# q and k of two consecutive batches projected together in a graph-attention layer

## What was changed

q and k are projected for a pair of batches (1 and 2, 3 and 4, ..., 29 and 30) with 512 moving columns. A unit is one 128-column chunk of q or of k for both batches; it fills a PSUM bank. A pair has six units, and a slot does three of them: the first three two slots ahead of the pair's first batch, the other three one slot ahead; slot 0 does all six of the first pair. Batch 0 (ahead of the slots) and batch 31 (one chunk in slot 29, two in slot 30) are projected alone with 256 columns. The high and low parts of x are now kept for two pairs, and x is loaded and split four batches ahead (batch s+4 in slot s). A unit is copied from PSUM by one operation of 512 columns instead of two of 256. qk_hi and qk_lo have twelve places of 256 columns instead of six. To make room, the mask has one buffer instead of two, and the second buffer of the transposed blocks and both of the result y lie in the memory of the raw weights. All slots are written out; there is no loop. The core of the diff:

```diff
-LOOP = (4, 28)
+
+
+UNITS = 3
...
-        w_raw = {k: sb(f"w{k}_raw", [P, C, H]) for k in "qkvf"}
+
+
+        opened = sb("opened", [P, 4 * C * H])
+        w_raw = {k: opened[:, i * C * H:(i + 1) * C * H].rearrange("p (c n) -> p c n", c=C)
+                 for i, k in enumerate("qkvf")}
...
-        xT_hi = pair("xT_hi", [P, C, T], F32R)
-        xT_lo = pair("xT_lo", [P, C, T], F32R)
+
+        xT_hi = pair("xT_hi", [P, C, 2, T], F32R)
+        xT_lo = pair("xT_lo", [P, C, 2, T], F32R)
...
-        mask = pair("mask", [P, J, T])
-
-
-
-        qk = sb("qk", [P, C, 2, T])
-        qk_hi, qk_lo = sb("qk_hi", [P, C, 2, T], F32R), sb("qk_lo", [P, C, 2, T], F32R)
+        mask = sb("mask", [P, J, T])
+
+
+
+        qk = sb("qk", [P, UNITS, 2 * T])
+
+        qk_hi = sb("qk_hi", [P, 4 * UNITS, T], F32R)
+        qk_lo = sb("qk_lo", [P, 4 * UNITS, T], F32R)
...
+        BLOCKS = J * HEADS * T
+        blocks = [sb("blocks0", [P, J, QUADS, HEADS, J, BLOCK]), opened[:, 0:BLOCKS].rearrange(
+            "p (k r h j b) -> p k r h j b", k=J, r=QUADS, h=HEADS, j=J)]
...
-        y = pair("y", [P, J, H])
+        late_hi, late_lo = qk_hi[:, UNITS:2 * UNITS], qk_lo[:, UNITS:2 * UNITS]
+        y = [opened[:, BLOCKS + i * J * H:BLOCKS + (i + 1) * J * H].rearrange("p (j d) -> p j d", j=J)
+             for i in range(2)]
...
-        def qk_bank(c, par):
-            return score_bank(QK_HEAD[c], 1 - par)
+        def qk_bank(i, s):
+
+            return score_bank(QK_HEAD[i], s % 2)
+
+        def pair_of(n):
+            return (n + 1) // 2, (n + 1) % 2
+
+        def x_of(pieces, n):
+            m, b = pair_of(n)
+            return pieces[m % 2][:, :, b]
+
+        def qk_place(i, h, n):
+
+
+            m, b = pair_of(n)
+            return UNITS * (2 * h + b if m % 2 == 0 else 2 * b + h) + i
+
+        def unit_places(i, h, m):
+
+            a, b = qk_place(i, h, 2 * m - 1), qk_place(i, h, 2 * m)
+            return slice(a, b + 1, b - a)
+
+        def qk_count(h, m):
+
+            return 2 * m + h
+
+        def units_of(s):
+
+            if s == 0:
+                return [(0, 1), (1, 1)]
+            return [(0, (s + 3) // 2) if s % 2 else (1, (s + 2) // 2)] if s < B - 3 else []
+
+        def chunks_of(s):
+
+            return {B - 3: (0,), B - 2: (1, 2)}.get(s, ())
+
+        def counted(s, i):
+
+            return 1 if s < 0 else min(s + 3, B - 1 + (s == B - 2 or i in chunks_of(s)))
+
+        def chunk_places(c, n):
+
+            a, b = [qk_place((2 * c + e) % UNITS, (2 * c + e) // UNITS, n) for e in range(2)]
+            return slice(a, b + 1, b - a)
+
+        def staged(i):
+            return qk[:, i].rearrange("p (u t) -> p u t", t=T)
...
-        def run(engine, slot):
-            for s in range(LOOP[0]):
-                slot(s, s % 2, s + 1)
...
-                if has(s + 3):
-                    load_xT(s + 3, 1 - par)
+                if has(s + 5):
+                    load_xT(s + 5, 1 - par)
...
+                if i == 0:
+                    pe.wait_ge(x_lo_done, 2 * m + 1)
+                unit = UNITS * h + i
+                kind, cols = "qk"[unit % 2], slice(unit // 2 * P, (unit // 2 + 1) * P)
+                hi, lo = xT_hi[m % 2], xT_lo[m % 2]
+                product3(qk_bank(i, s)[:],
+                         lambda c: (w_hi[kind][:, c, cols], hi[:, c]),
+                         lambda c: (w_lo[kind][:, c, cols], hi[:, c]),
+                         lambda c: (w_hi[kind][:, c, cols], lo[:, c])).then_inc(qk_mm[i], 1)
...
-                wait(pe, qk_done[c], s + 1)
+                if s in (0, B - 1):
+                    pe.wait_ge(qk_done[c], 1 if s == 0 else B)
+                else:
+                    for unit in (2 * c, 2 * c + 1):
+                        pe.wait_ge(qk_done[unit % UNITS], qk_count(unit // UNITS, pair_of(s)[0]))
+
                 if c < 2:
-                    wait(pe, qk_out_done[c + 1], s + 1)
-                elif not isinstance(s, int) or s > 0:
+                    for i in ((0, 1), (2,))[c]:
+                        pe.wait_ge(qk_out_done[i], counted(s - 1, i))
+                elif s > 0:
                     for j in range(J):
                         wait(pe, v_done[j], s + 1)
+                places = chunk_places(c, s)
+                q, kk = places.start, places.stop - 1
                 for j in range(J):
                     cols = slice(j * P, (j + 1) * P)
                     for i, (a, b) in enumerate([(qk_hi, qk_hi), (qk_lo, qk_hi), (qk_hi, qk_lo)]):
                         for e in range(2):
                             rows = slice(e * D, (e + 1) * D)
                             last = pe.matmul(score_bank(2 * c + e, par)[:, j * T:(j + 1) * T],
-                                             a[rows, c, 0, cols], b[rows, c, 1, :], start=(i == 0), stop=(i == 2))
+                                             a[rows, q, cols], b[rows, kk], start=(i == 0), stop=(i == 2))
...
+                for h, m in units_of(s):
+                    for i in range(UNITS):
+                        project_unit(s, h, m, i)
+                for c in chunks_of(s):
+                    project_last(s, c)
...
+            def unit_out(s, h, m, i):
+                act.wait_ge(qk_mm[i], qk_count(h, m))
+                act.wait_ge(qk_done[i], qk_count(h, m) - 1)
+                unit = UNITS * h + i
+                act.activation(qk[:, i], qk_bank(i, s)[:], ACT.Identity, bias=bcol[:, unit % 2, unit // 2:unit // 2 + 1]
+                               ).then_inc(qk_out_done[i], 1)
+
+            def unit_high(s, h, m, i):
+
+                act.wait_ge(qk_out_done[i], qk_count(h, m))
+                act.wait_ge(s_mm[HEADS - 2], s + 1)
+                act.wait_ge(s_mm[HEADS - 1], s + 1)
+                act.copy(qk_hi[:, unit_places(i, h, m)], staged(i)).then_inc(qk_hi_done[i], 1)
...
-                    qk_out(0, c, 0)
-                    qk_high(0, c)
-                x_high(1, 1)
+                    out_chunk(c, 0, -1)
+                    high_chunk(c, 0, -1)
+                x_high(1)
 
                 for h in range(4):
+                    if h == 2:
+                        x_high(2)
                     exps(0, h)
                 copy_v(0, 0, 0)
-                exps(0, 4)
-                exps(0, 5)
+
+                for i in range(UNITS):
+                    unit_out(0, 0, 1, i)
+                    unit_high(0, 0, 1, i)
+                    if i < 2:
+                        exps(0, 4 + i)
                 copy_v(0, 1, 0)
-                for c in range(C):
-                    qk_out(1, c, 1)
-                    qk_high(1, c)
-                    if c == 0:
-                        x_high(2, 0)
-                for j in range(J):
-                    copy_v(1, j, 1)
+                for i in range(UNITS):
+                    unit_out(0, 1, 1, i)
+                    unit_high(0, 1, 1, i)
+                x_high(3)
+                copy_v(1, 0, 1)
+                x_high(4)
+                copy_v(1, 1, 1)
...
-                    x_high(s + 2, par)
+                if has(s + 4):
+                    x_high(s + 4)
                 if has(s):
                     for h in range(3, HEADS):
                         exps(s, h)
+                for h, m in units_of(s):
+                    for i in range(UNITS):
+                        unit_out(s, h, m, i)
+                        unit_high(s, h, m, i)
+                for c in chunks_of(s):
+                    out_chunk(c, B - 1, s)
+                    high_chunk(c, B - 1, s)
...
+            def unit_low(h, m, i):
+
+                pool.wait_ge(qk_hi_done[i], qk_count(h, m))
+                at = unit_places(i, h, m)
+                pool.tensor_tensor(qk_lo[:, at], staged(i), qk_hi[:, at].bitcast(F32), ALU.subtract
+                                   ).then_inc(qk_done[i], 1)
...
+                        if s == 0 and h == 2:
+                            x_low(2)
+                        if s == 0 and h > 3:
+                            unit_low(0, 1, h - 4)
                         divide(s, h)
-
-                first = isinstance(s, int) and s == 0
-                if has(s + 2) and not first:
-                    x_low(s + 2, par)
+                if s == 0:
+                    unit_low(0, 1, 2)
+                if has(s + 4) and s > 0:
+                    x_low(s + 4)
                 if has(s - 2):
                     for j in range(J):
                         inv_std(s - 2, j)
-                if has(s + 1):
-                    for c in range(C):
-                        qk_low(s + 1, c)
-                if first:
-                    x_low(s + 2, par)
+                for h, m in units_of(s):
+                    for i in range(UNITS):
+                        if s > 0 or h > 0:
+                            unit_low(h, m, i)
+                for c in chunks_of(s):
+                    last_low(c)
+                if s == 0:
+                    x_low(3)
+                    x_low(4)
```

(138 more changed lines are left out.)

5 lines of the change are left out of this document (1 added, 4 removed).

## What the kernel has to compute

```python
q, k, v = heads(x @ Wq + bq), heads(x @ Wk + bk), heads(x @ Wv + bv)
scores = einsum('bhqd,bhkd->bhqk', q, k) / sqrt(64)
probs = softmax(scores + where(adj, 0.0, -9e15)[:, None], axis=-1)
ctx = einsum('bhqk,bhkd->bhqd', probs, v)      # back to (32, 256, 384)
out = layernorm(x + (ctx @ Wf + bf), axis=-1)  # eps 1e-5, no scale or shift
```

## Baseline

| | us |
|---|---|
| time, median of 3 | 593.18 |
| the profiled execution | 592.59 |
| its span | 590.4 |
| TensorE busy (PE) | 580.8 (98%) |
| weight loads busy (PEld) | 535.3 (91%) |
| VectorE busy (DVE) | 462.8 (78%) |
| ScalarE busy (ACT) | 423.4 (72%) |
| GpSimd busy (POOL) | 472.8 (80%) |

### Profiler output for the unedited kernel

One profiled execution on the slowest core, in us unless ns is written; L12 is line 12 of the kernel. 1 busy time (PEld: TensorE's weight loads), 2 busy tenths in 40 slices (PEclk: granted clock), 3 DMA queues, 4 the chain that ended last, 5 costly groups with the idle time before them and its releaser, 6 DMA issues.

```text
span 590.4 us, 15275 instructions
## 1 busy us (share of the span) xinstructions
PE 580.8 (98%) x4843; PEld 535.3 (91%) x4843; DVE 462.8 (78%) x1607; ACT 423.4 (72%) x1261; POOL 472.8 (80%) x419
## 2 busy tenths in 40 slices
PE   9999999999999999999999999999999999999995
PEld 8989999999999999999999999999999999999974
DVE  6669777788777798777797777887777887777976
ACT  6887786677786677776677776677866777866780
POOL 0799788888788987888878888887888878889682
PEclk9999999999999999999999999999999999999998
DMA  8346466565555575555665555665656655565662
GB/s 253 89 124 157 118 165 160 160 177 145 147 160 158 159 181 138 152 158 159 163 162 152 153 159 158 171 147 151 161 159 159 179 140 151 151 168 135 170 177 80
DMA packets 69975, 91.56 MB, mean 155 GB/s; under 512 B 10304, under 2 KB 65856, under 8 KB 69952
## 3 DMA queue, kind: packets, MB, share of 16 engines
q1 hardware_dynamic: 69952, 91.27, 58.6%
HBM read 29.89 MB, written 12.58 MB: 72 GB/s over the span
## 4 chain that ended last, share of the span: by engine, by line
PE 97%; DVE 1%; POOL 1%; issue 0%; ACT 0%; POOLq 0%; DVEq 0%
PE bank_s L285 53%; PE bank_c L285 16%; PE bank_c L346 14%; PE bank_s L329 12%; PE bank_s L366 1%; PE bank_s L425 0%; PE bank_c L432 0%; PE bank_s L432 0%; POOL xT_lo L793 0%; DVE stats L662 0%; DVE y L657 0%; DVE probs L626 0%; POOL qk_lo L821 0%; POOL rstd L815 0%; DVE ctx_lo L638 0%
## 5 line engine op out<-in xcount | busy, mean ns | idle before, releaser
L809 POOL TENSOR_TENSOR probs<-probs,inv 128x512 f32<-128x512 f32 x192 | 197.9, 1040 | 88.1 <-DVE inv L633 85.0
L626 DVE CUSTOM_DVE_ANT_0 probs<-bank_s,mask 128x256 f32<-128x256 f32 x384 | 141.5, 419 | 99.9 <-PE bank_s L329 99.9
L486 ACT ACTIVATE probs<-probs,least 128x256 f32<-128x256 f32 x384 | 190.7, 515 | 1.0 <-DVE least L626 0.8
L821 POOL TENSOR_TENSOR qk_lo<-qk,qk_hi 128x512 fp32r<-128x512 f32 x93 | 122.8, 1344 | 4.2 <-ACT qk_hi L512 4.1
L646 DVE STREAM_TRANSPOSE blocks<-probs 128x512 f32<-128x512 f32 x186 | 124.5, 693 | 0.0
L503 ACT ACTIVATE qk<-bank_s,bcol 128x256 f32<-128x256 f32 x96 | 45.7, 476 | 105.8 <-PE bank_s L285 105.7
L346 PE MATMUL bank_c<-probsT,v 128*64 128x256 f32 x720 | 84.3, 383 | 0.0
L285 PE MATMUL bank_s<-xT_lo,wk_hi 128*128 128x256 f32 x288 | 80.5, 280 | 0.0
L285 PE MATMUL bank_s<-xT_hi,wk_hi 128*128 128x256 f32 x288 | 80.5, 279 | 0.0
L285 PE MATMUL bank_s<-xT_lo,wq_hi 128*128 128x256 f32 x288 | 80.4, 280 | 0.0
L285 PE MATMUL bank_s<-xT_hi,wk_lo 128*128 128x256 f32 x288 | 80.4, 279 | 0.0
(11 more groups left out here) (83 smaller groups left out, 1441.5 us busy)
## 6 DMA issues: line engine op xcount, KB each, us to landing
probsT<-blocks SPq DMA_DIRECT2D x480, 96.0 KB, 2.1
xT_raw<-xT_dram SPq DMA_DIRECT2D x32, 384.0 KB, 3.1
resid<-x_dram SPq DMA_DIRECT2D x32, 384.0 KB, 4.6
out_dram<-y SPq DMA_DIRECT2D x31, 384.0 KB, 4.9
adj_in<-adj_dram SPq DMA_DIRECT2D x32, 64.0 KB, 2.7
blocks<-blocks SPq DMA_DIRECT2D x16, 96.0 KB, 2.1
wq_raw<-wq_dram SPq DMA_DIRECT2D x3, 192.0 KB, 4.1
wk_raw<-wk_dram SPq DMA_DIRECT2D x3, 192.0 KB, 3.8
```

What stands on the lines that cost most here:

```text
L486: e = act.activation(probs[:, h, j, :], probs[:, h, j, :], ACT.Exp, bias=least[:, h, j:j + 1], scale=-1.0, accum_out=total[:, h, j:j + 1])
L626: m = dve.tensor_tensor_reduce(probs[:, h, j, :], score_bank(h, par)[:, j * T:(j + 1) * T], mask[par][:, j, :], -SCALE, LEAST_START, ALU.a ...
L809: pool.tensor_tensor(probs[:, h], probs[:, h], inv[:, h, :].unsqueeze(2).to_broadcast((P, J, T)), ALU.mult).then_inc(probs_done[h], 1)
L821: pool.tensor_tensor(qk_lo[:, c], qk[:, c], qk_hi[:, c].bitcast(F32), ALU.subtract).then_inc(qk_done[c], 1)
```

## On the chip

The edit cost 1.1% of the run time.

The kernel with the change takes 600.0 us (median of 5, 598.55 to 600.54) beside 593.18 us before: a ratio of 1.0113, 95% interval 1.0099 to 1.0126, so it is slower by 1.1%. The profiled execution has a span of 597.2 us, 6.8 us more than the 590.4 us of before.

A forecast was written before the change was run, and what follows sets the result against it. The prediction took TensorE to bound the middle of the kernel. From 593.2 us it took off 6 for the wide products and added 1.2, giving about 588.4 us, range 585.3 to 592.3 (faster 0.83, same 0.09, slower 0.08).

The forecast's parts named there:

- what bounds the middle: Steady slots: TensorE alone carries the chain of waits, 17.87 us a slot; VectorE (14.3 us) and GpSimd (14.8 us) have room.
- the price of a wide product: q and k products: 512 columns at 0.224 to 0.229 us against 0.2354 for two narrow, saving 0.006 to 0.011 us each.
- the sum of it: All 810 wide products, slot 0 and 28 further slots: 4.9 to 9 us saved, taken as 6 us.
- writing the slots out is worth nothing: Slots: written-out ones took 17.88 us and nearly all looped ones 17.87, so writing them out should gain nothing by itself.
- the moved work counted as neutral: Slots 0, 29, 30: sum has no term for moved products; slots 29 and 30 hold 18 and 36 instead of 54.
- 1 to 1.5 us of waits for slots 29 and 30: End: slot 29 has 13.6 us of TensorE work, less than VectorE's 14.3, so 1 to 1.5 us of waits charged.
- 0.7 us of waiting for the low part of x of batch 2: Slot 0, before its first unit: this low part comes about 0.7 us later than TensorE would be ready, an estimate.
- The rival to a gain: Wide product costs twice the narrow; slot 0 waits some 2 us for x, ScalarE, GpSimd: about 596 us; slower 0.08.

## Afterwards

### Why the prediction was wrong

The forecast was 588.4 us, faster; the kernel takes 600.0 us, 6.8 us more than before. A slot is one turn of the software pipeline: in slot s TensorE makes the scores of batch s and the context product of batch s-1. Slots 0 and 1 are called the opening here, slots 28 and on the end.

**The main cause.** The change moves one batch's worth of q and k products, 54 narrow ones or 6.36 us of TensorE, from the last two slots, slots 29 and 30, where leaving them out gives little back, to slot 0, where they cost their full time; and it puts a load in the DMA queue ahead of the moves of the first blocks, where it waits. The two cost more than the wide products give. Each part was measured. The same 54 products added to slot 0 of the kernel before made it 6.4 us slower (599.18 beside 592.8 us). 51 of them left out of the end of the kernel before gained 1.1 us, and 54 put back at the end of the kernel after cost nothing in the medians (600.04 beside 600.0 us) and 0.9 us in the profiled executions. With the moves of batch 0 issued ahead of the load of x of batch 5 (and the high part of that x made later) the kernel after took 595.33 us, 4.7 less. The sum of the parts: 6.4 - 1.1 + 4.7 - 4.6 for the width is +5.4 of the +6.8 us. The profiled executions say the same by place: the opening, up to v of slot 2, is 11.8 us longer, the middle 4.0 us shorter and the end 1.0 us shorter. In the opening the changed kernel also waits 0.5 us for the low part of x of batch 2 and 0.6 us for a copy of v, while a wait of 0.9 us goes, and it comes to q and k of slot 0 0.46 us later; no run took these apart.

**Right: what bounds the middle, and the price of a wide product.** The prediction read TensorE as the bound of the steady slots and drew a line through the spacing of 256-column (0.1177 us) and 384-column products (0.1733 us), which put 512 columns at 0.229 us. Measured: 0.2292 us, and a slot of 17.72 us instead of 17.87. The Trainium skill, "TensorE: Matmul & The Clock Gate", section "Back-to-back issue gap", gives an isolated gap of N/2.4 + 2.5 ns on the warm clock, so about 216 ns at 512 columns. This trace does not agree, with 229 ns for these fp32r products and their weight loads, and a saving worked out from the page's fixed cost (an estimate, 810 x 0.0025 us) would be 2 us where 4.6 are seen.

**Mis-sized: the sum of it.** For the 810 wide products the prediction took 6 us out of a stated 4.9 to 9. Its line, not rounded, puts 512 columns at 0.2289 us and the saving at 810 x 0.0065 = 5.3 us; its lower end came from 0.006 us a product. The slots gave 0.153 us each, 4.0 us over 26 slots; for all 810 products it is 4.6 us (30 x 0.153).

**Right: writing the slots out is worth nothing.** With the wide products made as two narrow ones, all else left as changed, a written-out slot took 17.87 us, as the looped slots did.

**Wrong, the step that decided: the moved work counted as neutral.** The prediction added up TensorE's work over the whole kernel and charged 1 to 1.5 us of waits for slots 29 and 30. That is right only if a microsecond is worth the same everywhere. In slot 0 the added work was paid in full: 6.36 us of products put there made the kernel before 6.4 us slower. At the end 6.5 us of work left, and 3.8 us of waits on moved blocks and 1.5 us of slower clock came instead. There another loop sets the pace once a slot gets short. There is one probsT, the buffer that holds the transposed probabilities for the context product: the moves of a batch begin when the context product has read the last one, 16 issues take 10.2 to 11 us, the last lands 2.1 us later, and the context takes 2.8 us, so 15.5 us a slot. Beside it VectorE needs 13.3 us from the first scores to the last transposed blocks (549.83 to 563.1 us). In the kernel before slots were 17.87 us long and this was hidden. The chain of the kernel after in slots 28 and 29:

```profile
531.58 2.77 PE bank_c L424 x24
534.41 0.59 SPq L281
...
544.85 2.13 DMA probsT<-blocks
...
547.02 2.81 PE bank_c L424 x24
...
575.73 4.28 PE bank_c L512 x24
```

The step from context to context is 15.44 us, and slot 29 lost 1.8 us in that wait. In slot 30 it is VectorE's last transposes (to 563.1), then the moves (563.16 to 573.4) and their landing at 575.7 that release the context: 25.9 us from the first scores of slot 30 (549.83), as in the kernel before (544.56 to 570.62, 26.1 us), though TensorE had 18 products less to do. That context then took 4.28 us at a mean clock of 0.64, against 2.76 us in the kernel before: 1.5 us lost to the clock. With the wide products made as two narrow ones the clock held there, and the end took 69.9 us, 2.9 less than before the change, instead of 1.0 less. So by these two executions the 6.4 us that left the end were worth about 1 to 3 us. The prediction had compared slot 29's TensorE work, 13.6 us, with VectorE's 14.3 us busy and had not added up the move loop. In the opening nothing of the sort gives time back, since every later slot starts from where the opening ends.

**Wrong: the queue was not looked at.** The prediction charged slot 0 with 0.7 us of waiting for the low part of x of batch 2. That was about right: TensorE waited 0.5 us for it by the list of waits, 0.7 us by the spacing of its products. But x is split four batches ahead now and its load is issued five ahead (three before the change): in slot 0 that is the load of batch 5, and it waits for the low part of batch 3, which GpSimd reaches at 38.6 us. The load waited and everything behind it in the queue waited too, so the moves of batch 0, whose blocks are ready at about 30.6 us (where the moves start once nothing stands ahead of them), began at 39.48 us. The context product then waited 3.25 us and ran at a mean clock of 0.64, 1.6 us longer. That is the 4.7 to 4.8 us that came back when the moves were issued first.

**The rival to a gain.** The strongest way to a loss was said to be a wide product at twice the narrow one's price plus some 2 us of waits in slot 0 for x, ScalarE and GpSimd, 596 us. The first half is refuted by the 0.2292 us. Waits in the opening did come, 0.5 and 0.6 us of that kind, but the long one (3.25 us) was for moved blocks behind a held load, and the moved work was not in that rival.

**What stays open.** With the products of batch 2 left out of slot 0, on top of the moves issued first, the kernel took 593.31 us, 2.0 us less, where 3.5 to 6 were expected: TensorE then waited 0.9 us and 1.9 us for ScalarE, whose copies in slot 0 had doubled in columns. Runs of both kernels overlap, so the 2.0 us is rough. How much of the opening would come back if ScalarE's and GpSimd's part of batch 2 left slot 0 as well was not run.

### What to carry to other kernels

In a software pipeline ask of moved work not only how much it is but where it lands: ahead of the steady part it is paid in full, in the last slots taking it out may win little, as loops that a full slot kept out of sight set the pace (here moves and context, 15.5 us of 17.87). When a load is put further ahead, check what its wait holds up behind it in the same queue: one load waiting for GpSimd delayed 16 moves by 9 us. A better ratio in the steady slots (4.6 us over 30) was here no more than one such wait with the clock that followed it (4.7 us).

### What the runs showed of the hardware that was not expected

After some waits of TensorE the granted clock fell and after others of the same length it did not; each figure here is from one profiled execution. In the changed kernel, after 3.25 us of waiting in the opening, the 24 context products took 4.33 us at a mean granted clock of 0.64: 0.50, which is 1.2 GHz, from 51.5 to 54.5 us, and 1.00 from 55 us on. In the kernel with work added at the end the same place, after 3.1 us, took 2.81 us at 1.00; in the kernel with narrow products, after 3.9 us, 5.39 us at 0.50. At the end of the changed kernel a wait of 1.8 us was followed by 2.81 us at 1.00 and one of 2.0 us by 4.28 us at 0.64; in the kernel with the moves first a wait of 1.8 us was followed by 4.50 us at 0.62. The Trainium skill, "TensorE: Matmul & The Clock Gate", section "What's actually happening", gives a clock of 1.2 GHz after idling and of 2.4 GHz when busy. The stretches at 0.50 and at 1.00 agree with that.

Kernels with such waits also scatter. The one with only batch 1 in slot 0, with waits of 3.1, 2.1 and 1.9 us, ran from 591.1 to 597.5 us: its four runs at a mean clock of 0.991 to 0.992 took 594.7 us and more, its six at 0.994 to 0.997 took 593.4 us and less. The kernel before with work added in slot 0, whose longest wait is 1.1 us, ran from 599.06 to 599.28 us at 0.997 to 0.998. That the clock makes the scatter fits these figures; no run varied it alone.
